# One ring of three PSUM banks for row-maximum products and small operations, and one such product in front of the value products

## The chip, the cores and the metric

The kernel runs on one core of one Trainium2 chip. The metric is the time of one execution on the device, in microseconds, from 3 runs. The trace is that of one further, profiled execution of the same program.

The engines have the names of the profile: PE is TensorE's matmuls and PEld its weight loads, DVE is VectorE, ACT ScalarE, POOL GpSimd. In the text they are TensorE, VectorE, ScalarE and GpSimd.

## The reference

Cross attention of 256 queries on 512 keys in each of 4 batches, with 16 heads of 8 numbers, and after it a feed-forward network with 8 routed experts (2 per token) and a shared one:

```python
energy = jnp.einsum('nqhd,nkhd->nhqk', q, k)
energy = jnp.where(mask == 0, jnp.float32(-1e+20), energy)
attn = jax.nn.softmax(energy / np.float32(np.sqrt(D)), axis=3)
out = jnp.einsum('nhqk,nkhd->nqhd', attn, v).reshape(N, Lq, H * D)
return out @ W_out.T + b_out
...
x = x + _L0_xattn_ref(ctx_1024, ctx_1024, _layernorm(x, axis=-1), mask_Bx1xSxS2_ik1, L0_xattn_W_out, L0_xattn_b_out)
x = x + _L0_ffn_ref(_layernorm(x, axis=-1), L0_ffn_gate_w, ...)
```

## The kernel before

**Steps and units.** The attention is 16 steps, numbered n = 0 to 15: a step is one batch and one group of 4 heads, so steps 0 to 3 are batch 0, and so on. A step has four units, u = 0 to 3. A unit treats one block of 128 keys.

**What a unit does on TensorE.** In this order:

1. Two row-maximum products (`max_scores`, L1116), c = 0 and c = 1, for a unit that lies 7 units ahead (`LOOK`). They are scores with the queries on the partitions, and serve only to find the maximum of each row. Each is two matmuls of 512 columns. Product c uses rows 0 to 50 (c = 0) or 64 to 114 (c = 1) of the array, so one half of it.
2. The real scores (`scores`, L1153), transposed, in two halves of four matmuls of 256 columns. They are interleaved: maximum product 0, scores of half 1, maximum product 1, scores of half 0.
3. The mask, added by matmuls with the identity (`masked`, L1167), four of 512 columns.
4. In units 0 and 1, two of the four value products (`values`, L1182) of the step before, on all rows of the array.

At the start of unit 3, `transpose_out` (L1191) turns the attention output of the step before.

**The small operations.** `misc_ops` places seven kinds of them: `turn` (L1061, queries of the next batch), `shift` (L1069, the row maxima turned into the stacked queries of the next step), `oT` (L1073), `wout` (L1079), `xT` (L1083), `gate` (L1089) and `cwT`. Place "a" is ahead of the value products of a unit, place "b" behind them. `shift` stands at (u 1, "b") in each step from 1 on; `turn` at the end of steps 1, 3, 5, 7, 9 and 11; `gate` at the end of steps 6 and 10; `oT` in unit 0 and `wout` in unit 1 of steps 5, 9 and 13; `xT` in unit 0 of steps 6, 10 and 14.

**Banks.** Banks 0 to 3 hold scores. The maximum products have banks 4 and 5 (`MAXB`), one for each c, so a product waits until VectorE has read the one two before it. Bank 6 (`PVB`) holds values. Bank 7 (`MISC`) holds whatever small operation is under way, and each waits for the reader of the one before it.

**Readers.** VectorE reads each maximum product with one masked maximum (L819), in the order of the products. At unit 3, behind the two maxima, it normalises the step before (L828, L832), which sets `on_ok`; `oT` and the value products of the next step wait for that. Behind the maxima of unit 0 it does mask conversions (L794, L802) or statistics, and in unit 1 of steps 5, 9 and 13 the residual. ScalarE does the exponentials (L488) and copies `turn`, `shift`, `oT` and `xT` out of their bank.

**Order.** Each engine runs its instructions in the order in which the program writes them.

The maximum products of the loop end with unit 0 of step 14.

Of the kernel before, what the change touches and what calls it, by code (L numbers as in the profile page):

```python
# [110 lines left out]
def build(nc, x, ctxT, ctx, mask, maskT, wo, bo, gateT, gbias, ffn, cst, idb, outT, comb):  # L111
    with ExitStack() as st:
# [32 lines left out]
        junk = sb("junk", [P, QT, SK], BF16)  # L145
# [6 lines left out]
        oT = sb("oT", [P, SQ])  # L152
# [4 lines left out]
        xhat = [sb(f"xhat{i}", [P, QT, D]) for i in range(2)]  # L157
        mhalf = sb("mhalf", [P, QT])
        x1 = xs
        xn2 = sb("xn2", [P, TOK])  # L160
# [34 lines left out]

        H3 = [2, 4]

        def max_bank(n, w, c):

            tile = KT * n + w  # L200
            return (2 if tile < LOOK and tile % 2 else MAXB) + c

        def rows(st, b, c):

# [82 lines left out]
                misc_all += misc_ops(n, u, "a") + misc_ops(n, u, "b")  # L287
        misc_all += [(w, B - 1) for w in ("oT", "wout", "xT", "gate")] + [("cwT", 1)]
        misc_at = {op: i for i, op in enumerate(misc_all)}

        block = st.enter_context(nc.Block())

# [101 lines left out]
        def _(act):  # L394
# [19 lines left out]
            def q_copy(i, pairs=PAIRS // 2):  # L414
                act.wait_ge(misc_written, misc_at["turn", i] + 1)
                b, half = divmod(i, 2)
                first = PAIRS // 2 * half
                nc.scalar.copy(q_st[b][:, first:first + pairs, :].rearrange("p r q -> p (r q)"),  # L418
                               ps[:, MISC, 0:P * pairs].bitcast(BF16)).then_inc(q_ok, 1)

            def shift_rows(n):

                b, g = divmod(n, GROUPS)
                act.wait_ge(misc_written, misc_at["shift", n] + 1)
                nc.scalar.copy(q_st[b][:, 2 * g:2 * g + 2, :].rearrange("p r q -> p (r q)"),
                               ps[:, MISC, 0:SQ].bitcast(BF16)).then_inc(shift_ok, 1)

            def pv_copy(n):
                act.wait_ge(pv_ok, n + 1)
# [3 lines left out]

            def oT_copy(b):
                act.wait_ge(misc_written, misc_at["oT", b] + 1)
                nc.scalar.copy(oT[:], ps[:, MISC, 0:SQ]).then_inc(oT_ok, 1)

            def cwT_copy(h):
                act.wait_ge(misc_written, misc_at["cwT", h] + 1)
                if h:  # L440
                    act.wait_ge(comb_out, 16 * h)
                nc.scalar.copy(cwT[:], ps[0:E * HT, MISC, 0:P]).then_inc(cwT_ok, 1)

            def route_exp(h):
                act.wait_ge(ex_in, h + 1)
# [317 lines left out]
        def _(dve):  # L763
# [40 lines left out]
            def row_max(n, w, groups=range(CG)):  # L804
                b = n // GROUPS
                i, t = divmod(w, QT)
                tile = KT * n + w
                if n >= 2 and w == 0 and groups[0] == 0:
                    dve.wait_ge(sp_ok, n - 1)
                if w == 0 and n % GROUPS == 0 and b and groups[0] == 0:  # L810
                    dve.wait_ge(mask_ok, b)
                if n == 0 and groups[0] == 0:
                    dve.wait_ge(mask0_ok, t + 1)
                for c in groups:
                    dve.wait_ge(max_scored, CG * (GH * n + w) + c + 1)
# [3 lines left out]
                    V.tensor_tensor_reduce(out=junk[:, c, :], in0=ps[:, max_bank(n, w, c), :], in1=mask_b[:, QT * b + t, :],  # L819
                                           scale=1.0, scalar=LOWEST, op0=ALU.add, op1=ALU.max,  # L820
                                           accum_out=rmax[:, n % 2, col:col + 1]).then_inc(max_taken, 1)

# [12 lines left out]
            def residual(b):  # L835
                dve.wait_ge(misc_written, misc_at["wout", b] + 1)
                dve.wait_ge(xb_ok, b + 1)
                V.tensor_tensor(x1[:, QT * b:QT * (b + 1), :], ps[:, MISC, 0:SQ].rearrange("p (t d) -> p t d", t=QT),
                                xs[:, QT * b:QT * (b + 1), :], ALU.add).then_inc(x1_ok, 1)

            def gate_copy(b):
                dve.wait_ge(misc_written, misc_at["gate", b] + 1)
                V.tensor_copy(lg[:, QT * b:QT * (b + 1), :],
                              ps[:, MISC, 0:QT * E].rearrange("p (t e) -> p t e", e=E)).then_inc(lg_ok, 1)

            def misc_use(what, i):
                if what == "wout":
# [186 lines left out]
        def _(pe):  # L1034
# [4 lines left out]
            def misc_free(k):  # L1039

                if k:
                    what, i = misc_all[k - 1]
                    pe.wait_ge(READ[what], i + 1)
                    if (what, i) == ("xT", B - 1):
                        pe.wait_ge(xl_ok, B)

            def misc_op(what, i):
                misc_free(misc_at[what, i])
                out = ps[:, MISC, :]
                if what == "turn":  # L1050
                    b, half = divmod(i, 2)
                    if b:
                        pe.wait_ge(qp_ok, b)
                    else:
                        pe.wait_ge(qw_high, 2)
                        pe.wait_ge(qw_low, 5)
                    wide = q_wide[b % 2][:].rearrange("p t (r c) w -> p t r (c w)", c=CG)
                    for k in range(PAIRS):
                        r, t = divmod(k, QT)
                        bank = PVB if i == 0 and r >= 2 else MISC  # L1060
# [35 lines left out]
            def max_scores(n, w, groups=range(CG)):  # L1096
                b, g = divmod(n, GROUPS)
                i, t = divmod(w, QT)
                tile = KT * n + w
                if w == 0 and groups[0] == 0:  # L1100
                    if b == 0:
                        pe.wait_ge(k0_ok, g + 1)
                        if g < 2:
                            pe.wait_ge((k0_half, q0_half)[g], 1)
                    elif g == 0:
                        pe.wait_ge(k_stacked[b], 16 * CG * SLOTS)
                    if g % 2 == 0:
                        pe.wait_ge(q_ok, 2 * b + g // 2 + 1)
                for c in groups:
                    r = CG * tile + c  # L1110
                    ring = CG * (2 if tile < LOOK else 1)
                    if r >= ring:
                        pe.wait_ge(max_taken, r - ring + 1)
                    for part in range(CG):
                        half = RG * part
                        ins = T.matmul(ps[half:half + RG, max_bank(n, w, c), :],  # L1116
                                       rows(q_st, b, c)[:, 2 * g + i, P * t + half:P * t + half + RG],
                                       rows(k_st, b, c)[:, 2 * g + i, :], start=True, stop=True, skip_group_check=True)
                    ins.then_inc(max_scored, 1)

            def turn_k0(i):

# [126 lines left out]
            for n in range(STEPS):  # L1249
                for u in range(KT):  # L1250
                    if (n, u) == (STEPS - 1, 0):
                        pe.wait_ge(max_taken, QT * GH * STEPS)
                        h1(0)
                    if u == TURN_AT and n:
                        transpose_out(n - 1)
# [40 lines left out]
            def down(v):  # L1296
# [1 line left out]
                if v == 0:  # L1298
                    pe.wait_ge(on_ok, STEPS)
                if v == half_units(1)[0]:  # L1300
                    misc_free(len(misc_all))
# [78 lines left out]
```

## Time and profile before

| | us |
|---|---|
| median of 3 runs (217.29 to 217.44) | 217.41 |
| the profiled execution, own time | 217.2 |
| span in its trace | 215.4 |
| PE busy in the span | 200.5 (93%) |
| DVE busy | 164.0 (76%) |
| ACT busy | 144.9 (67%) |
| POOL busy | 131.6 (61%) |
| mean granted TensorE clock | 0.997 |

A row of the timeline gives the start, the length, the engine, the line, the operation with its output and input, how many were merged, and in brackets the idle time of that engine before it with what ended it. Starts of weight loads (PEld) tell best when TensorE takes up a piece of work. In front of a change from half-array to full-array work, PEld shows about 0.3 us of idle time even where nothing is late, since the matmuls ahead still stream.

### The profile page before, as it was taken

What the parts mean: (1) busy time and instruction counts of PE and PEld (TensorE: products, weight loads), DVE (VectorE), ACT (ScalarE), POOL (GpSimd) and SP (SyncE); (2) the same over time, 40 slices, a digit from 0 to 9 for tenths busy, and PEclk for the clock granted to TensorE, in tenths of its full rate; (3) what the DMA queues carried; (4) which work ended last, traced back from release to release, by engine and by line L of the source; (5) the groups of instructions that cost most, each with busy time, mean ns of one, the idle gap of its engine ahead of it and who ended that gap; (6) DMA issues with size and microseconds to landing.
All of it is one profiled execution on the core that took longest, in us unless ns stands there. A gap on an engine that the chain in (4) does not pass through costs nothing.

```text
span 215.4 us, 5606 instructions
## 1 busy us (share of the span) xinstructions
PE 200.5 (93%) x2166; PEld 126.2 (59%) x2166; DVE 164.0 (76%) x420; ACT 144.9 (67%) x181; POOL 131.6 (61%) x219
## 2 busy tenths in 40 slices
PE   1899999999999999999999999999989999999993
PEld 1564445454555544554544455788868888888871
DVE  4999988988798888987889901578986648667673
ACT  4672679888788787878877868468545455656541
POOL 6067997789797967936415800587804756567740
PEclk9999999999999999999999999999999999999998
DMA  5744995634017320040000003311005421422003
GB/s 168 252 99 102 279 319 166 174 78 166 3 36 235 100 76 3 0 125 6 3 0 3 0 6 108 113 52 49 2 6 148 166 53 34 142 76 68 0 0 97
DMA packets 14858, 18.91 MB, mean 88 GB/s; under 512 B 1456, under 2 KB 9456, under 8 KB 14832
## 3 DMA queue, kind: packets, MB, share of 16 engines
q1 hardware_dynamic: 14224, 18.17, 28.2%
q10 hardware_dynamic: 608, 0.39, 0.7%
q8 instruction: 17, 0.28, 0.6%
q14 instruction: 9, 0.07, 0.1%
HBM read 14.59 MB, written 0.56 MB: 70 GB/s over the span
## 4 chain that ended last, share of the span: by engine, by line
PE 68%; DVE 21%; issue 4%; ACT 3%; DMA 2%; POOL 0%; DVEq 0%; ACTq 0%
PE ps L1197 28%; PE ps L1182 15%; DVE junk L819 13%; PE ps L1116 8%; PE ps L1167 4%; PE ps L1153 4%; PE ps L1069 2%; DMA vN<-in_ctx 2%; PE ps L1061 2%; DVE g_p L983 1%; PE ps L1079 1%; DVE prob L978 1%; DVE k_st L983 1%; PE ps L1089 1%; PE ps L1073 1%
## 5 line engine op out<-in xcount | busy, mean ns | idle before, releaser
L819 DVE CUSTOM_DVE_ANT_0 junk<-ps,mask_b 128x512 bf16<-128x512 f32 x128 | 82.5, 687 | 11.9 <-PE ps L1116 11.5
L488 ACT ACTIVATE prob<-ps 128x1024 f32<-128x1024 f32 x64 | 65.5, 1026 | 21.5 <-PE ps L1167 21.4
L751 POOL TENSOR_TENSOR prob<-prob 128x512 f32<-128x512 f32 x32 | 44.5, 1412 | 38.2 <-ACT prob L506 28.5
L1116 PE MATMUL ps<-k_st,q_st 51*64 51x512 bf16 x256 | 43.0, 392 | 5.0 <-ACT q_st L418 0.8
L1197 PE MATMUL ps<-xn_p,w_p 128*128 128x512 f32 x168 | 42.8, 398 | 0.0
L1153 PE MATMUL ps<-q_st,k_st 51*64 51x256 bf16 x512 | 42.0, 278 | 0.0
L1197 PEld LDWEIGHTS ps<-xn_p,w_p 128*128 128x128 f32 x168 | 30.8, 188 | 6.9 <-issue 0.4
L1182 PE MATMUL ps<-prob,v_st 128*32 128x256 f32 x512 | 34.1, 385 | 0.2 <-ACT prob L488 0.2
L1116 PEld LDWEIGHTS ps<-k_st,q_st 51*64 51x64 bf16 x256 | 13.8, 104 | 25.1 <-issue 11.5
L506 ACT ACTIVATE prob<-ps 128x1024 f32<-128x1024 f32 x17 | 17.5, 1028 | 16.2 <-PE ps L1197 14.3
L1167 PE MATMUL ps<-mask_t,identb 64*64 64x512 bf16 x128 | 24.7, 377 | 0.0
L1167 PE MATMUL ps<-mask_s,identb 64*64 64x512 bf16 x128 | 24.7, 378 | 0.0
L1182 PEld LDWEIGHTS ps<-prob,v_st 128*32 128x32 f32 x512 | 13.4, 109 | 14.6 <-ACT prob L488 6.2
L655 POOL CAST q_wide<-rmax 128x8 bf16<-128x8 f32 x16 | 5.6, 352 | 19.9 <-DVE rmax L819 19.9
L1153 PEld LDWEIGHTS ps<-q_st,k_st 51*64 51x64 bf16 x512 | 16.3, 105 | 1.7 <-issue 1.3
L978 DVE TENSOR_TENSOR ps<-prob,ps 128x1024 f32<-128x1024 f32 x11 | 13.5, 1227 | 3.1 <-POOL prob L751 2.7
L1222 PE MATMUL ps<-identb 128*128 128x256 bf16 x48 | 8.8, 323 | 4.6 <-DMA identb<-in_idb 4.6
L1167 PEld LDWEIGHTS ps<-mask_s,identb 64*64 64x64 bf16 x128 | 12.6, 106 | 0.0
L1167 PEld LDWEIGHTS ps<-mask_t,identb 64*64 64x64 bf16 x128 | 12.4, 106 | 0.0
L1197 PE MATMUL ps<-xn_p,k_st 128*128 128x512 f32 x48 | 12.1, 395 | 0.0
L1197 PE MATMUL ps<-k_st,w_p 128*128 128x512 f32 x42 | 11.1, 400 | 0.8 <-DVE k_st L983 0.8
L983 DVE TENSOR_TENSOR k_st<-ps,k_st 128x1024 fp32r<-128x1024 f32 x5 | 6.1, 1224 | 6.9 <-ACT k_st L513 6.9
(139 smaller groups left out, 334.9 us busy)
## 6 DMA issues: line engine op xcount, KB each, us to landing
prob<-comb_dram SPq DMA_DIRECT2D x16, 256.0 KB, 3.3
w_raw<-in_ffn SPq DMA_DIRECT2D x9, 384.0 KB, 4.1
k_st<-k_part SPq DMA_DIRECT2D x36, 64.0 KB
mask_i<-in_mask SPq DMA_DIRECT2D x4, 512.0 KB, 4.7
mask_ti<-in_maskT SPq DMA_DIRECT2D x4, 512.0 KB, 6.1
mask_s<-mask_t SPq DMA_DIRECT2D x8, 128.0 KB, 2.8
vN<-in_ctx SPq DMA_DIRECT2D x1, 768.0 KB, 8.1
kT<-in_ctxT SPq DMA_DIRECT2D x1, 512.0 KB, 8.9
```

Of the source, the lines that this page charges most:

```text
L488: nc.scalar.activation(prob[n % 2][:, u].rearrange("p j q -> p (j q)"), ps[:, bank:bank + 2, :].rearrange("p a q -> p (a q)"), ACT.Exp, sc ...
L506: nc.scalar.activation(sil[v % 2], ps[:, H1(v):H1(v) + MT, :].rearrange("p m t -> p (m t)"), ACT.Silu).then_inc(sil_ok, 1)
L751: G.tensor_tensor(own, own, cb[k % 3], ALU.mult).then_inc(scaled_ok, 1)
L819: V.tensor_tensor_reduce(out=junk[:, c, :], in0=ps[:, max_bank(n, w, c), :], in1=mask_b[:, QT * b + t, :], scale=1.0, scalar=LOWEST, op0=A ...
L978: V.tensor_tensor(product(v), sil[v % 2], ps[:, bank:bank + MT, :].rearrange("p m t -> p (m t)"), ALU.mult).then_inc(gat_ok, 1)
L983: V.tensor_tensor(g_p[v % 2][1].rearrange("p m t -> p (m t)"), product(v), g_p[v % 2][0].bitcast(F32).rearrange("p m t -> p (m t)"), ALU.s ...
L1116: ins = T.matmul(ps[half:half + RG, max_bank(n, w, c), :], rows(q_st, b, c)[:, 2 * g + i, P * t + half:P * t + half + RG], rows(k_st, b, c ...
L1153: T.matmul(ps[half:half + RG, 2 * (u % 2) + c, SQ * i:SQ * (i + 1)], rows(k_st, b, c)[:, 2 * g + i, P * u + half:P * u + half + RG], rows( ...
L1167: ins = T.matmul(ps[half:half + RG, 2 * (u % 2) + c, :].rearrange("p (i q) -> p i q", i=2), identb[RG * c:RG * (c + 1), 0, RG * c:RG * (c ...
L1182: ins = T.matmul(ps[32 * j:32 * j + 32, PVB, 0:SQ], v_st[:, n % GROUPS, u, j, :], prob[n % 2][:, u, j, :], start=(u == 0), stop=(u == KT - 1),
L1197: ins = T.matmul(ps[:, bank, :], lhs[a], rhs[b], start=start and k == 0, stop=stop and k == 2, skip_group_check=True)
L1222: T.matmul(ps[:, PVB, 0:2 * P], identb[:, 0, :], identb[:].rearrange("p a b -> p (a b)"), start=True, stop=True)
```

## The change

- The seven kinds of small operations and the maximum products share one ring of three banks, 7, 4 and 5. Each takes the next bank in turn and waits for the reader of what stood there, that is of the operation three places earlier. `home` and `earlier` hold the two. The last step and the operations behind the loop keep to bank 7.
- In every step the first maximum product of unit 2 moves ahead: it stands in unit 1, behind the mask and the small operation of place "a", in front of the value products. In odd steps the first product of unit 1 also moves, to the same place in unit 0. So unit 2, and in odd steps unit 1, keep only product c = 1 of their own.
- VectorE's unused output `junk` rotates over three parts, and `oT` takes the memory of `xhat[1]`.

```diff
+        RING = [MISC, MAXB, MAXB + 1]
+        def sooner(n, u):
+            return u == 1 or (u == 0 and n % 2 == 1)
+        def units(n, u):
+            first = CG * (KT * n + u + LOOK)
+            mine = range(first + sooner(n, u - 1), first + CG + sooner(n, u))
+            return [[r for r in mine if r < CG * TILES and (r < first + CG) == now] for now in (True, False)]
...
+        def settle(op, bank):
+            home[op], earlier[op], holder[bank] = bank, holder[bank], op
...
+        for n in range(STEPS):
+            for u in range(KT):
+                own, ahead = units(n, u)
+                ahead = [("max", r) for r in ahead]
+                for op in [("max", r) for r in own] + misc_ops(n, u, "a") + ahead + misc_ops(n, u, "b"):
+                    settle(op, RING[places % len(RING)] if n < STEPS - 1 else MISC)
+                    places += 1
...
+            def taken(op):
+                if op:
+                    what, i = op
+                    pe.wait_ge(READ[what], i + 1)
...
-                    ring = CG * (2 if tile < LOOK else 1)
-                    if r >= ring:
-                        pe.wait_ge(max_taken, r - ring + 1)
+                    if tile >= LOOK:
+                        taken(earlier["max", r])
+                    elif r >= 2 * CG:
+                        pe.wait_ge(max_taken, r - 2 * CG + 1)
...
+                    own, ahead = units(n, u)
                     for c in range(CG):
-                        if KT * n + u + LOOK < TILES:
-                            max_scores(*divmod(KT * n + u + LOOK, KT), [c])
+                        if c < len(own):
+                            max_unit(own[c])
                         if (n, u) != (0, 0):
                             scores(n, u, 1 - c)
...
                     for op in misc_ops(n, u, "a"):
                         misc_op(*op)
+                    for r in ahead:
+                        max_unit(r)
                     if u in VALUES_AT and n:
                         values(n - 1, VALUES_AT[u])
```

On the other engines the order of the instructions stays as it was. On TensorE two places show the change. The rows carry the line numbers of their own kernel: of the changed one, L1154 is a maximum product, L1195 scores, L1209 the mask, L1224 values, L1110 `oT`, L1116 `wout`, L1106 `shift`.

TensorE, step 9, from the mask of unit 0 to the scores of unit 1, before:

```order
L1167 MATMUL ps<-mask_t,identb 64x512
L1073 MATMUL ps<-cs,o_nat 128x128 [waits on_ok,shift_ok]
L1073 MATMUL ps<-cs,o_nat 128x128
L1182 MATMUL ps<-prob,v_st 32x256 [waits on_ok,v_placed,exp_ok]
L1182 MATMUL ps<-prob,v_st 32x256 x7
L1116 MATMUL ps<-k_st,q_st 64x512 [waits max_taken,exp_ok]
L1116 MATMUL ps<-k_st,q_st 64x512
L1153 MATMUL ps<-q_st,k_st 64x256 x4
L1116 MATMUL ps<-k_st,q_st 64x512 [waits max_taken]
L1116 MATMUL ps<-k_st,q_st 64x512
L1153 MATMUL ps<-q_st,k_st 64x256 x4
```

And changed:

```order
L1209 MATMUL ps<-mask_t,identb 64x512
L1110 MATMUL ps<-cs,o_nat 128x128 [waits on_ok,max_taken]
L1110 MATMUL ps<-cs,o_nat 128x128
L1154 MATMUL ps<-k_st,q_st 64x512 [waits max_taken]
L1154 MATMUL ps<-k_st,q_st 64x512
L1224 MATMUL ps<-prob,v_st 32x256 [waits on_ok,v_placed,exp_ok]
L1224 MATMUL ps<-prob,v_st 32x256 x7
L1154 MATMUL ps<-k_st,q_st 64x512 [waits max_taken,exp_ok]
L1154 MATMUL ps<-k_st,q_st 64x512
L1195 MATMUL ps<-q_st,k_st 64x256 x8
```

The first maximum product of unit 1 now stands between `oT` and the value products, with a wait on VectorE. Unit 1 itself has one product and then eight matmuls of scores in a row. `oT` waits for VectorE's `max_taken` where it waited for ScalarE's `shift_ok`.

TensorE, step 8, from the value products of unit 1 to the end of unit 2, changed:

```order
L1154 MATMUL ps<-k_st,q_st 64x512 [waits max_taken]
L1154 MATMUL ps<-k_st,q_st 64x512
L1224 MATMUL ps<-prob,v_st 32x256 [waits exp_ok]
L1224 MATMUL ps<-prob,v_st 32x256 x7
L1106 MATMUL ps<-identb,q_wide 128x128 [waits sp_ok,max_taken]
L1106 MATMUL ps<-identb,q_wide 128x128 x3
L1154 MATMUL ps<-k_st,q_st 64x512 [waits max_taken,exp_ok]
L1154 MATMUL ps<-k_st,q_st 64x512
L1195 MATMUL ps<-q_st,k_st 64x256 x8
L1209 MATMUL ps<-mask_t,identb 64x512
L1209 MATMUL ps<-mask_s,identb 64x512 x2
L1209 MATMUL ps<-mask_t,identb 64x512
```

The first row pair is the product that stood at the head of unit 2. It comes alone between the mask of unit 1 and the value products.

## Rows read from the trace of the kernel before

**Rows 1.** The page: TensorE's granted clock in 40 slices of the span, in tenths.

```profile
PEclk9999999999999999999999999999999999999998
```

**Rows 2.** The page: the chain that ended last, by engine and line.

```profile
PE ps L1197 28%; PE ps L1182 15%; DVE junk L819 13%; PE ps L1116 8%; PE ps L1167 4%; PE ps L1153 4%; PE ps L1069 2%; DMA vN<-in_ctx 2%; PE ps L1061 2%; DVE g_p L983 1%; PE ps L1079 1%; DVE prob L978 1%; DVE k_st L983 1%; PE ps L1089 1%; PE ps L1073 1%
```

**Rows 3.** The waits: engine, line, waited for, us in total, times, longest.

```profile
ACT prob L488 <- PE ps L1167: 21.4, 47, 1.8
DVE junk L819 <- PE ps L1116: 11.5, 21, 0.9
PEld ps L1116 <- DVE rmax L819: 9.8, 28, 0.5
```

**Rows 4.** Timeline, weight loads: end of step 7, units 0 and 1 of step 8.

```profile
73.15 0.14 PEld L1116 LDWEIGHTS ps<-k_st,q_st 51*64 51x64 bf16 x2 [0.28 <-issue]
...
73.70 0.11 PEld L1116 LDWEIGHTS ps<-k_st,q_st 51*64 51x64 bf16 x2 [0.38 <-DVE rmax L819]
...
74.26 0.45 PEld L1061 LDWEIGHTS ps<-identb,q_wide 128*128 128x128 bf16 x8 [0.31 <-issue]
74.81 0.11 PEld L1116 LDWEIGHTS ps<-k_st,q_st 51*64 51x64 bf16 x2
...
75.59 0.59 PEld L1182 LDWEIGHTS ps<-prob,v_st 128*32 128x32 f32 x16 [0.31 <-ACT prob L488]
```

**Rows 5.** Timeline, weight loads: unit 3 of step 8 and unit 0 of step 9.

```profile
79.96 0.14 PEld L1116 LDWEIGHTS ps<-k_st,q_st 51*64 51x64 bf16 x2 [0.29 <-issue]
...
80.51 0.11 PEld L1116 LDWEIGHTS ps<-k_st,q_st 51*64 51x64 bf16 x2 [0.38 <-DVE rmax L819]
...
81.79 0.11 PEld L1116 LDWEIGHTS ps<-k_st,q_st 51*64 51x64 bf16 x2 [0.38 <-DVE rmax L819]
...
82.35 0.20 PEld L1073 LDWEIGHTS ps<-cs,o_nat 128*128 128x128 f32 x2 [0.31 <-issue]
82.72 0.59 PEld L1182 LDWEIGHTS ps<-prob,v_st 128*32 128x32 f32 x16 [0.17 <-issue]
```

**Rows 6.** Timeline, VectorE, the same stretch.

```profile
79.76 0.69 DVE L819 CUSTOM_DVE_ANT_0 junk<-ps,mask_b 128x512 bf16<-128x512 f32 x1
...
80.43 0.69 DVE L819 CUSTOM_DVE_ANT_0 junk<-ps,mask_b 128x512 bf16<-128x512 f32 x1
...
81.04 0.69 DVE L819 CUSTOM_DVE_ANT_0 junk<-ps,mask_b 128x512 bf16<-128x512 f32 x1
...
81.89 0.22 DVE L832 TENSOR_TENSOR o_nat<-ps,rsum 128x64 f32<-128x64 f32 x1
82.03 0.68 DVE L819 CUSTOM_DVE_ANT_0 junk<-ps,mask_b 128x512 bf16<-128x512 f32 x1
```

**Rows 7.** Timeline: unit 2 of step 8, weight loads and VectorE's first maximum.

```profile
78.69 0.11 PEld L1116 LDWEIGHTS ps<-k_st,q_st 51*64 51x64 bf16 x2
...
79.47 0.20 PEld L1191 LDWEIGHTS ps<-cs,pv_sb 128*128 128x128 f32 x2 [0.31 <-issue]
...
79.14 0.69 DVE L819 CUSTOM_DVE_ANT_0 junk<-ps,mask_b 128x512 bf16<-128x512 f32 x1 [0.69 <-PE ps L1116]
```

**Rows 8.** Timeline, weight loads: a unit without maximum products, step 15.

```profile
127.27 0.15 PEld L1153 LDWEIGHTS ps<-q_st,k_st 51*64 51x64 bf16 x8
...
127.84 0.59 PEld L1182 LDWEIGHTS ps<-prob,v_st 128*32 128x32 f32 x16 [0.31 <-issue]
```

**Rows 9.** Timeline, matmuls within unit 0 of step 8.

```profile
75.06 0.38 PE L1116 MATMUL ps<-k_st,q_st 51*64 51x512 bf16 x2
...
75.27 0.38 PE L1167 MATMUL ps<-mask_t,identb 64*64 64x512 bf16 x1
```

**Rows 10.** Timeline, weight loads: both maximum products alone, ahead of the loop.

```profile
13.83 0.14 PEld L1116 LDWEIGHTS ps<-k_st,q_st 51*64 51x64 bf16 x4 [0.21 <-DVE rmax L819]
14.19 0.45 PEld L1134 LDWEIGHTS ps<-identb,prob 128*128 128x128 bf16 x8 [0.23 <-issue]
```

**Rows 11.** Timeline, ScalarE: the copy of `shift`, step 8.

```profile
78.80 0.58 ACT L425 COPY q_st<-ps 128x512 bf16<-128x512 bf16 x1
```

More of the change, by code:

```diff
@@ L144, in build @@
         v_st = sb("v_st", [P, GROUPS, KT, GH, 32])
-        junk = sb("junk", [P, QT, SK], BF16)
+        junk = sb("junk", [P, 3, SK], BF16)
         rmax = sb("rmax", [P, 2, QT * GH])
@@ L157, in build @@
         xhat = [sb(f"xhat{i}", [P, QT, D]) for i in range(2)]
+        oT = xhat[1][:].rearrange("p t d -> p (t d)")
         mhalf = sb("mhalf", [P, QT])
@@ L289, in build @@
         misc_at = {op: i for i, op in enumerate(misc_all)}
+        home, earlier = {}, {}
+        holder = {MISC: None, MAXB: ("max", CG * (LOOK - 1)), MAXB + 1: ("max", CG * LOOK - 1)}
+        def settle(op, bank):
+            home[op], earlier[op], holder[bank] = bank, holder[bank], op
+        for op in misc_all[:3]:
+            settle(op, MISC)
+        places = 0
+        for n in range(STEPS):
[5 more added lines that the diff above has]
+                    places += 1
+        for op in misc_all[-5:]:
+            settle(op, MISC)
         block = st.enter_context(nc.Block())
@@ L418, in q_copy @@
                 nc.scalar.copy(q_st[b][:, first:first + pairs, :].rearrange("p r q -> p (r q)"),
-                               ps[:, MISC, 0:P * pairs].bitcast(BF16)).then_inc(q_ok, 1)
+                               ps[:, home["turn", i], 0:P * pairs].bitcast(BF16)).then_inc(q_ok, 1)
             def shift_rows(n):
@@ L425, in shift_rows @@
                 nc.scalar.copy(q_st[b][:, 2 * g:2 * g + 2, :].rearrange("p r q -> p (r q)"),
-                               ps[:, MISC, 0:SQ].bitcast(BF16)).then_inc(shift_ok, 1)
+                               ps[:, home["shift", n], 0:SQ].bitcast(BF16)).then_inc(shift_ok, 1)
             def pv_copy(n):
@@ L435, in oT_copy @@
                 act.wait_ge(misc_written, misc_at["oT", b] + 1)
[L436 removed]
+                nc.scalar.copy(oT, ps[:, home["oT", b], 0:SQ]).then_inc(oT_ok, 1)
             def cwT_copy(h):
@@ L818, in row_max @@
                     col = GH * t + CG * i + c
-                    V.tensor_tensor_reduce(out=junk[:, c, :], in0=ps[:, max_bank(n, w, c), :], in1=mask_b[:, QT * b + t, :],
+                    V.tensor_tensor_reduce(out=junk[:, (CG * tile + c) % 3, :], in0=ps[:, max_bank(n, w, c), :], in1=mask_b[:, QT * b + t, :],
                                            scale=1.0, scalar=LOWEST, op0=ALU.add, op1=ALU.max,
@@ L843, in gate_copy @@
                 V.tensor_copy(lg[:, QT * b:QT * (b + 1), :],
-                              ps[:, MISC, 0:QT * E].rearrange("p (t e) -> p t e", e=E)).then_inc(lg_ok, 1)
+                              ps[:, home["gate", b], 0:QT * E].rearrange("p (t e) -> p t e", e=E)).then_inc(lg_ok, 1)
             def misc_use(what, i):
@@ L1037, in _ @@
             READ = {"turn": q_ok, "shift": shift_ok, "oT": oT_ok, "wout": x1_ok, "xT": xn2_ok, "gate": lg_ok, "cwT": cwT_ok}
-            def misc_free(k):
-                if k:
-                    what, i = misc_all[k - 1]
+            READ["max"] = max_taken
+            def taken(op):
+                if op:
+                    what, i = op
                     pe.wait_ge(READ[what], i + 1)
-                    if (what, i) == ("xT", B - 1):
+                    if op == ("xT", B - 1):
                         pe.wait_ge(xl_ok, B)
             def misc_op(what, i):
-                misc_free(misc_at[what, i])
-                out = ps[:, MISC, :]
+                taken(earlier[what, i])
+                out = ps[:, home[what, i], :]
                 if what == "turn":
@@ L1059, in misc_op @@
                         r, t = divmod(k, QT)
-                        bank = PVB if i == 0 and r >= 2 else MISC
+                        bank = PVB if i == 0 and r >= 2 else home[what, i]
                         ins = T.transpose(ps[:, bank, RG * k:RG * (k + 1)].bitcast(BF16), wide[:, t, PAIRS // 2 * half + r],
@@ L1251, in _ @@
                     if (n, u) == (STEPS - 1, 0):
-                        pe.wait_ge(max_taken, QT * GH * STEPS)
+                        taken(holder[MAXB])
+                        taken(holder[MAXB + 1])
                         h1(0)
@@ L1300, in down @@
                 if v == half_units(1)[0]:
-                    misc_free(len(misc_all))
+                    taken(holder[MISC])
                 for m in range(MT):
```

16 lines of the change are left out of this document (10 added, 6 removed).

## The prediction

> **What bounds the kernel now.** I read the page first. TensorE is busy for 93% of the span, and its clock stands at the upper level (2.4 GHz) in nearly every slice [rows 1], so neither the clock nor a transfer is the limit. The chain of the end holds TensorE lines almost throughout, with one guest: VectorE's row maximum, L819, with 13% [rows 2]. The table of waits says how that guest gets in: weight loads of the maximum products wait 9.8 us in 28 places for VectorE, while VectorE waits 11.5 us for TensorE's products [rows 3]. So the two take turns in being late. ScalarE waits 21.4 us for the mask matmuls and has room [rows 3].
>
> The timeline gives the size of the waits. A unit with both maximum products and no wait takes 74.81 to 75.59, 0.78 us [rows 4]. Unit 3 takes 73.15 to 74.26, 1.11 us: its second product finds its bank taken, and 0.33 us are lost [rows 4]. The other length of unit 3 comes where no small operation stands between it and the next step: both units together take 79.96 to 82.35, 2.39 us in place of 1.56, so 0.83 are lost [rows 5]. There are 8 places of the first kind (ends of steps 1, 3, 5, 6, 7, 9, 10, 11) and 5 of the second (2, 4, 8, 12, 13). With 0.25 at the start of step 1 that is 8 x 0.33 + 5 x 0.83 + 0.25 = 7.0 us. This is all that a better ring can bring in the attention. Between these places TensorE has no gap beyond the pipeline's own.
>
> **What the change adds to TensorE.** No matmul is added, but some lose their company.
>
> A product that is moved stands alone. Before, product 0 streamed beside scores of the other half of the array: a unit without products takes 127.27 to 127.84, 0.57 us [rows 8], against 0.78 with both, so the pair costs 0.21 us, what 512 columns take at 2.4 GHz. A lone product streams 512 columns too, and nothing runs beside it, since the mask before it uses both halves and the values behind it all rows. I take 0.21 us. It can cost nothing at best. At worst it is a stretch of its own, for which 13.83 to 14.19, 0.36 us, is the nearest row [rows 10].
>
> The unit that keeps only product 1 saves nothing. Its half of the array has to stream product, scores and mask, 3 x 512 columns, which is 0.64 us as before. The scores of the other half come behind those of this half in program order. Starts in the trace follow the program: second product 75.06, mask 75.27 [rows 9], 0.21 later. With product 1 first, the last scores begin half a product (0.1 us) after that point. I take 0.78 + 0.10 us, with 0 as the lower bound and 0.21 (a whole pass) as the upper.
>
> The Trainium skill, TensorEngine Tiling (Array Packing), Key Properties, says that different tiles can run weight loads and matmuls in parallel. By that rule the 0.10 is 0 and the sum 2.0 us less. The starts in the trace stand in program order [rows 9], and I follow them.
>
> **Where VectorE is late next.** I count from s, the first load of unit 3. VectorE starts on a product 0.45 us after its load (78.69 to 79.14) [rows 7], takes one every 0.61, and a bank comes free 0.75 after the start of its maximum (79.76 to the load at 80.51) [rows 5, 6]. Unit 2 now delivers one product only, so VectorE is idle at s, and unit 3 has no wait: its banks come from unit 2 and from `shift`, copied by 79.38 in the trace before [rows 11], against a load of that product at 80.2 at the earliest. Its two maxima start at s + 0.45 and s + 1.06 and free their banks at 1.20 and 1.81. Normalising ends 81.04 to 82.11, 1.07 us, after the second maximum began, and the next maximum starts 0.99 after it [rows 6]. So `on_ok` comes at about s + 2.18, and the next step's first maximum starts at 2.05 and frees its bank at 2.80.
>
> *With `turn` or `gate` behind unit 3 (8 places).* The small operation takes 0.55 (74.26 to 74.81) [rows 4]. The second product of the next unit would load at 0.78 + 0.55 + 0.22 = 1.55, but its bank is the one freed at 1.81: three places earlier is unit 3's second product, because the small operation has a place in the ring. It waits 0.26. Before, 0.33. Gain 8 x 0.07 = 0.6 us.
>
> *Nothing between, no `oT` (ends of 2 and 13).* The second product waits until 1.20, and the unit ends 0.56 after that (81.79 to 82.35) [rows 5], at 1.76. After step 2 the lone product waits for 1.81 and ends at 2.15. The value products then need `on_ok`, 2.18. Before, 2.39. Gain 2 x 0.21 = 0.4 us, the lone product included.
>
> *Nothing between, with `oT` (ends of 4, 8, 12).* `oT` needs `on_ok`, 2.20, and ends 0.37 later (82.35 to 82.72) [rows 5], at 2.57. The lone product behind it stands three places after the first product of this step, whose bank is free at 2.80 only. From release to the next full-array load it takes 0.56 - 0.22 = 0.34, so the value products start at 3.14. Before, 82.72 - 79.96 = 2.76. Loss 3 x 0.38 = 1.1 us. Queued behind this wait are the value products and everything of unit 1. ScalarE and GpSimd, which wait for those, start later by the same.
>
> **The sum**, against the profiled execution's own 217.2 us (span 215.4; the median of the runs is 217.4):
>
> - lone products not yet counted: 13 in unit 1 of steps 1 to 13, and 3 in unit 0 of steps 1, 7, 11: 16 x 0.21 = +3.4;
> - units with product 1 alone: 13 unit 2s and 7 odd unit 1s: 20 x 0.10 = +2.0;
> - the boundaries: -0.6 - 0.4 + 1.1 = +0.1;
> - start of step 1: -0.25.
>
> Together +5.2 us, or 222.4; on the scale of the runs' median 222.6. Step 0 is paced by VectorE and I leave it at 0 (0.3 either way). What follows the attention is only shifted: the last step's chain runs through the same value products. With the bounds of the two prices (0 to 0.10 and on to 0.21; 0.21 up to 0.36) this case's own range is 220.4 to 224.6. The `junk` and `oT` edits cost nothing: same instructions, and the readers and writers of `xhat[1]` are separated by `oT` and `xT` in the ring's order already.
>
> **Rivals.**
>
> *The halves of the array run apart.* If scores of half 0 may pass those of half 1, the 0.10 goes (-2.0), and in unit 1 of odd steps the lone product 0 fills the half that the missing product left empty, 7 x 0.21 = -1.5. Result 217.4 + 5.2 - 3.5 = 219.1. Against it is the program order of the starts [rows 9].
>
> *The third bank takes up the whole burst: faster.* VectorE now gets a product in front of the value products, where it idled 0.69 us at unit 2 [rows 7]. If that head start carries over the end of a step, all 7.0 us go and only the added 20 x 0.21 + 20 x 0.10 = 6.2 stay: 216.6. With the halves apart as well, 213.1. It decides at one point: whether the second maximum of unit 3 frees its bank by s + 1.55, when the next unit wants it, and not at 1.81. For it speaks the 9.8 us of waits of just this kind [rows 3]. Against it, VectorE has nothing to read at s, since unit 2 sends only one product, so the head start is spent before the burst. The Trainium skill, Perfetto Trace Analysis, Matmuls, says that independent matmul groups should rotate through different PSUM banks so that reading one overlaps the next. That is this rival's rule.
>
> *The added waits and work meet and nothing is left to measure* (within 0.2%, about 0.4 us, which is what runs of this kernel can tell from no change): lone products at half price and half of the boundary waits gone, about 217.4.
>
> *The lone product costs a stretch of its own each time:* 0.36, and more where the values have to restart: 226.
>
> *The change does not do what it says.* The order of TensorE's instructions shows both moves, so this gets no chance of its own.
>
> **Chances.** My case (220.4 to 224.6) 0.50; halves apart (218 to 220.4) 0.14; third bank absorbs (213.1 to 217.0) 0.22; no difference 0.06; dearer (above 224.6) 0.08. The range 215.4 to 224.6 leaves out the dear case and part of the fast one, together under 0.2. Faster 0.22, same 0.06, slower 0.72. Since my case holds half, its own range stands above.
>
> **What would show it.** In the changed trace I expect: unit 3 at 0.78 us; the second product after a `turn` waiting some 0.26 for VectorE; unit 2 at 0.88; 0.21 us more between the mask of unit 1 and its values; and in steps 5, 9 and 13 a lone product that waits for VectorE behind `oT`, with values starting 3.14 us after unit 3. If unit 2 is still 0.78, the halves run apart. If the second product after a `turn` does not wait, the third bank absorbs the burst, and the forecast is wrong in sign.

## The result, and the profile after

| | before | changed |
|---|---|---|
| median of 5 runs, us | 217.44 | 219.37 (219.15 to 220.53) |
| ratio | | 1.0097 (1.0076 to 1.0119) |
| profiled execution: own time, span | 217.2, 215.4 | 219.37, 217.5 |
| mean granted TensorE clock | 0.997 | 1.0 |

The change makes the kernel 1.9 us slower. The forecast was 5.2 us slower. So the sign came, but not half of the size.

The page of the changed kernel, chain and TensorE's groups, against [rows 2] (L1239 is the feed-forward line, L1224 values, L1154 maximum products, L854 VectorE's row maximum, L1209 mask, L1195 scores, L1233 the turn of the attention output, L1098 `turn`, L1126 `gate`):

```profile
PE 71%; DVE 17%; issue 4%; ACT 3%; DMA 2%; POOL 0%; DVEq 0%; ACTq 0%
PE ps L1239 28%; PE ps L1224 15%; PE ps L1154 10%; DVE junk L854 8%; PE ps L1209 6%; PE ps L1195 5%; PE ps L1233 3%; PE ps L1106 2%; DMA vN<-in_ctx 2%; DVE g_p L1018 1%; PE ps L1116 1%; DVE prob L1013 1%; DVE k_st L1018 1%; PE ps L1264 1%; DVE ps L926 1%
```

VectorE's maximum has 8% of the chain where it had 13%: it holds TensorE up less. TensorE's share of the chain grew instead, from 68% to 71%. The waits, against [rows 3]:

```profile
DVE junk L854 <- PE ps L1154: 12.2, 32, 0.8
PEld ps L1154 <- DVE rmax L854: 7.1, 23, 0.7
PEld ps L1106 <- DVE rmax L854: 4.1, 10, 0.5
```

The maximum products wait 7.1 us in place of 9.8. Nearly all of the 4.1 us at `shift` (L1106) is the pipeline's own idle time, 10 times 0.41 us, which stood under "issue" before.

Weight loads of the changed kernel, end of step 7 and unit 0 of step 8, against [rows 4]:

```profile
73.63 0.11 PEld L1154 LDWEIGHTS ps<-k_st,q_st 51*64 51x64 bf16 x2 [0.17 <-issue]
...
74.41 0.45 PEld L1098 LDWEIGHTS ps<-identb,q_wide 128*128 128x128 bf16 x8 [0.31 <-issue]
74.96 0.10 PEld L1154 LDWEIGHTS ps<-k_st,q_st 51*64 51x64 bf16 x2
...
75.44 0.11 PEld L1154 LDWEIGHTS ps<-k_st,q_st 51*64 51x64 bf16 x2 [0.34 <-DVE rmax L854]
...
76.00 0.59 PEld L1224 LDWEIGHTS ps<-prob,v_st 128*32 128x32 f32 x16 [0.31 <-issue]
```

Unit 3 (73.63 to 74.41) is down from 1.11 to 0.78 us, and the unit behind `turn` (74.96 to 76.00) is up from 0.78 to 1.04: the second product waits there, as forecast, 0.26. The idle time ahead of unit 3 reads 0.17, where it was 0.28.

The weight loads from step 8's unit 2 to step 9's values, against [rows 5, 7]:

```profile
79.32 0.11 PEld L1154 LDWEIGHTS ps<-k_st,q_st 51*64 51x64 bf16 x2
...
80.09 0.20 PEld L1233 LDWEIGHTS ps<-cs,pv_sb 128*128 128x128 f32 x2 [0.31 <-issue]
80.46 0.11 PEld L1154 LDWEIGHTS ps<-k_st,q_st 51*64 51x64 bf16 x2 [0.17 <-issue]
...
81.66 0.11 PEld L1154 LDWEIGHTS ps<-k_st,q_st 51*64 51x64 bf16 x2 [0.19 <-DVE rmax L854]
...
82.71 0.20 PEld L1110 LDWEIGHTS ps<-cs,o_nat 128*128 128x128 f32 x2 [0.80 <-DVE rmax L854]
83.26 0.11 PEld L1154 LDWEIGHTS ps<-k_st,q_st 51*64 51x64 bf16 x2 [0.34 <-DVE rmax L854]
83.59 0.59 PEld L1224 LDWEIGHTS ps<-prob,v_st 128*32 128x32 f32 x16 [0.23 <-issue]
```

Values start 3.13 us after unit 3 (80.46 to 83.59); 3.14 was forecast. But two things are not as forecast. Unit 2 with product 1 alone takes 79.32 to 80.09, 0.77 us and not 0.88. And the turn of the outputs (L1233) takes 80.09 to 80.46, 0.37, where it was 79.47 to 79.96, 0.49, before. In the trace of before those 0.12 us were a hidden wait, which the row names "issue": the first product of unit 3 also found its bank taken. In all 13 steps its load comes 0.81 to 0.82 us after VectorE starts on the product that stood in this bank (79.14 and 79.96 in step 8). And where no product follows, in step 14, the turn took 0.37 us in the kernel before too:

```profile
122.52 0.20 PEld L1191 LDWEIGHTS ps<-cs,pv_sb 128*128 128x128 f32 x2 [0.31 <-issue]
122.89 0.15 PEld L1153 LDWEIGHTS ps<-q_st,k_st 51*64 51x64 bf16 x8 [0.17 <-issue]
```

Matmuls of unit 2 of step 11 in the changed kernel show why such a unit costs nothing extra:

```profile
101.73 0.40 PE L1154 MATMUL ps<-k_st,q_st 51*64 51x512 bf16 x2
101.75 0.49 PE L1195 MATMUL ps<-q_st,k_st 51*64 51x256 bf16 x6
101.99 0.38 PE L1209 MATMUL ps<-mask_t,identb 64*64 64x512 bf16 x1
102.00 0.38 PE L1209 MATMUL ps<-mask_s,identb 64*64 64x512 bf16 x1
102.08 0.27 PE L1195 MATMUL ps<-q_st,k_st 51*64 51x256 bf16 x2
102.19 0.38 PE L1209 MATMUL ps<-mask_s,identb 64*64 64x512 bf16 x1
```

In the program all eight score matmuls stand ahead of the mask. On the chip two mask matmuls start at 101.99 and 102.00, and two score matmuls only at 102.08, behind them. The half without a product goes on to its mask while the other half is still at its scores.

Weight loads of the changed kernel: unit 1 of step 4 (both products and a lone one), of step 11 (product 1 and a lone product 0), and the lone product behind `wout` in step 9:

```profile
47.77 0.11 PEld L1154 LDWEIGHTS ps<-k_st,q_st 51*64 51x64 bf16 x2 [0.41 <-issue]
...
48.75 0.16 PEld L1224 LDWEIGHTS ps<-prob,v_st 128*32 128x32 f32 x8 [0.41 <-issue]
...
99.61 0.11 PEld L1154 LDWEIGHTS ps<-k_st,q_st 51*64 51x64 bf16 x2 [0.41 <-ACT prob L523]
...
100.40 0.16 PEld L1224 LDWEIGHTS ps<-prob,v_st 128*32 128x32 f32 x8 [0.33 <-issue]
...
86.00 0.11 PEld L1154 LDWEIGHTS ps<-k_st,q_st 51*64 51x64 bf16 x2
86.33 0.16 PEld L1224 LDWEIGHTS ps<-prob,v_st 128*32 128x32 f32 x8 [0.23 <-issue]
```

These are 0.98, 0.79 and 0.33 us. So a lone product costs 0.20 behind a full unit, 0.01 behind one that left its half empty, and 0.33 between two pieces of full-array work.

A last difference lies outside the places that I looked at. The changed kernel at the end of step 14, TensorE's `gate` (L1126), VectorE's read of it, and the first feed-forward matmul:

```profile
125.09 0.52 PEld L1126 LDWEIGHTS ps<-gate_sb,xn 128*128 128x128 f32 x4 [0.31 <-issue]
...
125.74 0.17 DVE L878 COPY lg<-ps 128x16 f32<-128x16 f32 x1 [0.32 <-PE ps L1126]
125.99 0.30 PEld L1239 LDWEIGHTS ps<-xn_p,w_p 128*128 128x128 f32 x2 [0.38 <-issue]
```

`gate` of step 14 has a place in the ring, in a bank that the first feed-forward matmul needs. That matmul now waits for VectorE: 0.90 us from load to load, where the trace of before has these two rows 0.44 apart:

```profile
123.45 0.52 PEld L1089 LDWEIGHTS ps<-gate_sb,xn 128*128 128x128 f32 x4 [0.31 <-issue]
123.89 1.24 PEld L1197 LDWEIGHTS ps<-xn_p,w_p 128*128 128x128 f32 x6
```

### The profile page after: what moved, and what is told of

Same layout as the page of the kernel before. It is cut to its first block, busy times and chain, and to the rows that moved or that the text cites. A ratio compares the mean times of both kernels' runs of the same rounds, so it can differ in the third digit from the quotient of the medians.

```text
span 217.5 us, 5608 instructions
## 1 busy us (share of the span) xinstructions
PE 202.9 (93%) x2166; PEld 128.6 (59%) x2166; DVE 163.9 (75%) x420; ACT 145.4 (67%) x181; POOL 131.9 (61%) x219
## 4 chain that ended last, share of the span: by engine, by line
PE 71%; DVE 17%; issue 4%; ACT 3%; DMA 2%; POOL 0%; DVEq 0%; ACTq 0%
PE ps L1239 28%; PE ps L1224 15%; PE ps L1154 10%; DVE junk L854 8%; PE ps L1209 6%; PE ps L1195 5%; PE ps L1233 3%; PE ps L1106 2%; DMA vN<-in_ctx 2%; DVE g_p L1018 1%; PE ps L1116 1%; DVE prob L1013 1%; DVE k_st L1018 1%; PE ps L1264 1%; DVE ps L926 1%
## 5 line engine op out<-in xcount | busy, mean ns | idle before, releaser
L854 DVE CUSTOM_DVE_ANT_0 junk<-ps,mask_b 128x512 bf16<-128x512 f32 x128 | 83.0, 686 | 12.4 <-PE ps L1154 12.2
L1154 PE MATMUL ps<-k_st,q_st 51*64 51x512 bf16 x256 | 44.4, 393 | 2.4 <-ACT q_st L453 0.8
L1239 PE MATMUL ps<-xn_p,w_p 128*128 128x512 f32 x168 | 42.9, 398 | 0.3 <-issue 0.3
L1195 PE MATMUL ps<-q_st,k_st 51*64 51x256 bf16 x512 | 40.0, 277 | 0.0
L1239 PEld LDWEIGHTS ps<-xn_p,w_p 128*128 128x128 f32 x168 | 30.8, 188 | 7.3 <-issue 0.8
L1224 PE MATMUL ps<-prob,v_st 128*32 128x256 f32 x512 | 34.1, 385 | 0.7 <-DVE o_nat L867 0.5
L1209 PE MATMUL ps<-mask_t,identb 64*64 64x512 bf16 x128 | 28.7, 378 | 0.0
L1209 PE MATMUL ps<-mask_s,identb 64*64 64x512 bf16 x128 | 28.6, 377 | 0.0
L1154 PEld LDWEIGHTS ps<-k_st,q_st 51*64 51x64 bf16 x256 | 13.3, 104 | 21.4 <-issue 8.8
L1224 PEld LDWEIGHTS ps<-prob,v_st 128*32 128x32 f32 x512 | 13.6, 109 | 16.0 <-issue 8.3
L1195 PEld LDWEIGHTS ps<-q_st,k_st 51*64 51x64 bf16 x512 | 15.5, 105 | 1.7 <-issue 1.5
L1209 PEld LDWEIGHTS ps<-mask_s,identb 64*64 64x64 bf16 x128 | 12.6, 106 | 0.0
L1209 PEld LDWEIGHTS ps<-mask_t,identb 64*64 64x64 bf16 x128 | 12.4, 106 | 0.0
L1239 PE MATMUL ps<-xn_p,k_st 128*128 128x512 f32 x48 | 12.1, 395 | 0.0
L1239 PE MATMUL ps<-k_st,w_p 128*128 128x512 f32 x42 | 11.1, 400 | 0.8 <-DVE k_st L1018 0.8
```

The lines of the kernel that those rows point to most:

```text
L854: V.tensor_tensor_reduce(out=junk[:, (CG * tile + c) % 3, :], in0=ps[:, max_bank(n, w, c), :], in1=mask_b[:, QT * b + t, :], scale=1.0, sc ...
L1154: ins = T.matmul(ps[half:half + RG, max_bank(n, w, c), :], rows(q_st, b, c)[:, 2 * g + i, P * t + half:P * t + half + RG], rows(k_st, b, c ...
L1195: T.matmul(ps[half:half + RG, 2 * (u % 2) + c, SQ * i:SQ * (i + 1)], rows(k_st, b, c)[:, 2 * g + i, P * u + half:P * u + half + RG], rows( ...
L1209: ins = T.matmul(ps[half:half + RG, 2 * (u % 2) + c, :].rearrange("p (i q) -> p i q", i=2), identb[RG * c:RG * (c + 1), 0, RG * c:RG * (c ...
L1224: ins = T.matmul(ps[32 * j:32 * j + 32, PVB, 0:SQ], v_st[:, n % GROUPS, u, j, :], prob[n % 2][:, u, j, :], start=(u == 0), stop=(u == KT - 1),
L1239: ins = T.matmul(ps[:, bank, :], lhs[a], rhs[b], start=start and k == 0, stop=stop and k == 2, skip_group_check=True)
```

## The experiments

The theory after this reading: the ring brings a little, the moves cost more, and `gate` costs 0.46 at the end. The rival: the two parts need each other, and moving products ahead is what feeds VectorE.

### The ring alone

```diff
         def sooner(n, u):
-            return u == 1 or (u == 0 and n % 2 == 1)
+            return False
```

> The shared ring of three banks alone; every maximum product stays at the head of its own unit. Theory (the ring brings the gain and the moves cost it): the changed kernel's trace has unit 3 at 0.78 us where it had 1.11, the turn of the outputs at 0.37 in place of 0.49, and the unit behind a turn at 1.05 in place of 0.78. Without moves: 13 x 0.12 + 8 x 0.07 + 0.14 x 5 + 0.25 = 3.1 us less than before, and 0.46 more where the first feed-forward matmul now waits for the reader of gate: 217.4 - 2.6 = 214.8. Rival (the two parts need each other: the ring works because products come early): unit 3 keeps a wait for VectorE and the time is within 0.4 us of before, 217.4.

Measured 216.19 us (215.96 to 216.57), ratio 0.9933 (0.9913 to 0.9952). Faster than before, as the theory has it, but by 1.3 us and not 2.6. Its weight loads behind step 7:

```profile
73.50 0.45 PEld L1098 LDWEIGHTS ps<-identb,q_wide 128*128 128x128 bf16 x8 [0.31 <-DVE rmax L854]
74.06 0.14 PEld L1154 LDWEIGHTS ps<-k_st,q_st 51*64 51x64 bf16 x2
...
74.61 0.11 PEld L1154 LDWEIGHTS ps<-k_st,q_st 51*64 51x64 bf16 x2 [0.37 <-DVE rmax L854]
...
75.17 0.16 PEld L1224 LDWEIGHTS ps<-prob,v_st 128*32 128x32 f32 x8 [0.31 <-issue]
```

Unit 3 has lost its 0.33 us of waiting, but the unit behind `turn` now takes 1.11 and has it instead. From unit 3 to the end of that unit it is 2.45 us (72.72 to 75.17), and 2.44 before (73.15 to 75.59). So the third bank alone passes this wait on by one unit and removes nothing of it. What the ring does remove is the hidden 0.12 ahead of unit 3 in each of 13 steps, and 0.07 at each of the 5 ends of a step without a small operation (2.33 for 2.40).

The rest of the expected gain is missing. The 0.25 at the start of step 1 comes back at once, since `shift` of that step now waits for VectorE: from the value products to `shift` it takes 28.58 to 29.86 in place of 28.39 to 29.41. And the feed-forward start pays its 0.45 as in the changed kernel. That makes 1.6 + 0.35 - 0.45 = 1.5 us of gain, against 1.3 in the medians.

### The moves alone

```diff
-                    settle(op, RING[places % len(RING)] if n < STEPS - 1 else MISC)
+                    settle(op, MAXB + op[1] % CG if op[0] == "max" else MISC)
```

> The moves of the changed kernel alone: maximum products keep their two banks, small operations keep their own. Theory: unit 3 loses its wait here too, since unit 2 sends one product only, but each lone product in front of values finds its bank unread (13 places, some 0.65 us each) and costs its 0.21 to 0.33: 217.4 + 8.5 + 3.7 - 4.2 = 225.4. Rival (moving a product ahead is what feeds VectorE, the third bank is a luxury): 217.0 or less.

Measured 228.2 us (225.93 to 230.13), ratio 1.0389 (1.0353 to 1.0425). The rival falls. Its weight loads in unit 1 of step 8:

```profile
81.83 0.11 PEld L1154 LDWEIGHTS ps<-k_st,q_st 51*64 51x64 bf16 x2 [0.41 <-issue]
...
83.14 0.11 PEld L1154 LDWEIGHTS ps<-k_st,q_st 51*64 51x64 bf16 x2 [0.85 <-DVE rmax L854]
83.47 0.16 PEld L1224 LDWEIGHTS ps<-prob,v_st 128*32 128x32 f32 x8 [0.23 <-issue]
```

The lone product waits for VectorE, and unit and product take 1.64 us where the full ring has 0.98. So the moves need the ring, but the ring doesn't need the moves. The runs fall into two groups: three at 225.9 to 226.4 us with a granted clock of 0.999 to 1.0, and three at 230.0 to 230.1 with 0.977 to 0.978. The trace is of the first group, which is 0.5 to 1.0 us above the expectation; the median lies between the two.

### Only the move out of unit 2

```diff
-            return u == 1 or (u == 0 and n % 2 == 1)
+            return u == 1
```

> The changed kernel with the move out of unit 2 only (a lone product in unit 1 of every step, none in unit 0). Theory: lone products cost 0.21 in 10 steps and 0.33 behind wout in 3, 3.1 us; the boundaries of steps 4, 8 and 12 lose the wait of the lone product behind oT. From ring_only's 214.8 this is 217.9, and 1.4 less than the changed kernel's 219.4. Rival (the move out of unit 0 of odd steps is what pays): slower than the changed kernel, above 219.4.

Measured 218.09 us (217.79 to 218.95), ratio 1.0027 (1.0010 to 1.0043). This stands 1.9 above the ring alone and 1.3 below the changed kernel: the move out of unit 2 costs by itself, and the moves out of unit 1 add to it. The expected 217.9 is close, but by two errors that cancel: the ring alone stood 1.4 us above the 214.8 that it started from, and the moves added 1.9 us and not 3.1. The lone products have the price that was expected (0.99 us for the unit and product behind it, 77.47 to 78.46 in step 8). But the moved product makes each end of a step 0.07 to 0.08 us shorter than with the ring alone (2.37 for 2.45 with a small operation, 2.26 for 2.33 without), about 1 us in 13 steps, and `shift` of step 1 waits 0.2 less. So the rival of the two parts has this small share of truth.

### The changed kernel without the move behind `oT`

```diff
-            return u == 1 or (u == 0 and n % 2 == 1)
+            return u == 1 or (u == 0 and n in (1, 3, 7, 11))
```

> The changed kernel, but in steps 5, 9 and 13 the product is not moved out of unit 1 into the place behind oT. Theory (there it waits for the bank of the step's own first product): values start 2.25 + 0.37 = 2.62 us after unit 3 in place of 3.13, and unit 1 keeps its length, so 3 x 0.51 = 1.5 us less than the changed kernel's 219.4: 217.9. Rival (on_ok holds the value products back anyway, and VectorE only starves in its stead): 219.0 to 219.4.

Measured 217.73 us (217.66 to 218.89), ratio 1.0017 (1.0001 to 1.0033): 1.6 less than the changed kernel, 1.5 expected. Its weight loads at the end of step 8:

```profile
79.85 0.11 PEld L1154 LDWEIGHTS ps<-k_st,q_st 51*64 51x64 bf16 x2 [0.17 <-issue]
...
82.10 0.20 PEld L1110 LDWEIGHTS ps<-cs,o_nat 128*128 128x128 f32 x2 [0.80 <-DVE rmax L854]
82.47 0.16 PEld L1224 LDWEIGHTS ps<-prob,v_st 128*32 128x32 f32 x8 [0.17 <-issue]
```

Values start 2.62 us after unit 3, and 3.13 in the changed kernel. Of the 0.51 us, 0.18 is the lone product's wait (0.55 from `oT` to its load, where `oT` alone takes 0.37), and 0.33 is the product itself between two pieces of full-array work. In three steps this is nearly as much as the whole change costs, 1.9 us; the other costs and gains nearly cancel. It also tells where the moves out of unit 1 cost: with them in steps 1, 3, 7 and 11 only, the time is 217.73, and with none of them 218.09 (the ranges overlap). There they cost nothing that shows. In step 7 units 0 and 1 take 1.28 and 0.79 us with the move, and 1.05 and 0.99 without it.

### The small operations of step 14 out of the ring

```diff
-                    settle(op, RING[places % len(RING)] if n < STEPS - 1 else MISC)
+                    settle(op, RING[places % len(RING)] if (n, u) <= (STEPS - 2, 0) else MISC)
```

> The changed kernel, with the small operations of step 14 back in bank 7 behind its first unit, so that the first feed-forward matmul (bank 4) no longer waits for VectorE to read gate. Theory: gate to that matmul takes 0.44 in place of 0.90, the time is 0.46 less, 218.9. Rival (the wait is passed on: the next exponential or value product was late anyway): 219.4, unchanged.

Measured 218.83 us (218.64 to 219.22), ratio 1.0054 (1.0035 to 1.0074), 0.5 less than the changed kernel. The two loads are 0.44 apart again:

```profile
124.88 0.52 PEld L1126 LDWEIGHTS ps<-gate_sb,xn 128*128 128x128 f32 x4 [0.31 <-issue]
125.32 0.30 PEld L1239 LDWEIGHTS ps<-xn_p,w_p 128*128 128x128 f32 x2
```

The same edit on the ring alone:

> The shared ring without any move, and the small operations of step 14 back in bank 7 behind its first unit. Theory (the wait of the first feed-forward matmul for the reader of gate costs 0.46 here too): ring_only's 216.2 less 0.46 is 215.7. Rival (hidden in this version): 216.2.

Measured 215.82 us (215.53 to 216.56), ratio 0.9918 (0.9894 to 0.9942). The medians differ by 0.37 from the ring alone, near the 0.46, though the ranges of the two overlap. One trace of each agrees: from the first load of a maximum product to the first feed-forward load it is 111.96 us with the ring alone (11.14 to 123.10) and 111.52 here (10.66 to 122.18), 0.44 less.

### The matmuls of a unit grouped by half of the array

Is it so that the halves run apart, or did a unit with one product only happen to fit? On the ring alone:

```diff
                         if (n, u) != (0, 0):
-                            scores(n, u, 1 - c)
+                            scores(n, u, c)
```

> ring_only with the units' matmuls grouped by half of the array: product 0 and scores 0, then product 1 and scores 1, so that neighbours in the program use the same half. Theory (the halves run apart, and a matmul starts when its half is free, whatever stands before it): a unit stays at 0.78 us and the time at 216.2, within 1 us. Rival (matmuls start in program order): a half pass of 0.43 us more in each of 57 units, 24 us, 240.

Measured 217.98 us (217.72 to 218.80), ratio 1.0020 (1.0005 to 1.0035). A unit without a wait, weight loads:

```profile
87.57 0.13 PEld L1154 LDWEIGHTS ps<-k_st,q_st 51*64 51x64 bf16 x4
...
88.36 0.20 PEld L1233 LDWEIGHTS ps<-cs,pv_sb 128*128 128x128 f32 x2 [0.31 <-issue]
```

0.79 us with product 0, scores 0, product 1, scores 1 in the program. Starts in program order would have cost 24 us by the estimate made before the run. The 1.8 us over the ring alone are more than the 1 us that I allowed. Most of them, 8 x 0.17 = 1.4, lie in the units with a wait, and the rows show it, again weight loads:

```profile
90.09 0.11 PEld L1154 LDWEIGHTS ps<-k_st,q_st 51*64 51x64 bf16 x2
...
90.61 0.11 PEld L1154 LDWEIGHTS ps<-k_st,q_st 51*64 51x64 bf16 x2 [0.16 <-DVE rmax L854]
...
91.37 0.59 PEld L1224 LDWEIGHTS ps<-prob,v_st 128*32 128x32 f32 x16 [0.31 <-issue]
```

1.28 in place of 1.11. A semaphore wait of product 1 holds back everything behind it in the program. With the ring alone the half of product 1 does its scores during the wait, and has the product and its mask left; grouped, it has product, scores and mask left. From the release to the next piece of work it is 0.76 us here (90.61 to 91.37), and 0.56 with the ring alone (74.61 to 75.17). That the wait holds the other half too, the ring alone shows: the scores of the half that does not wait are loaded right behind the release at 74.61:

```profile
74.62 0.14 PEld L1195 LDWEIGHTS ps<-q_st,k_st 51*64 51x64 bf16 x4
```

And in the grouped unit the matmuls of the two halves start out of program order again, once the wait is over. The scores of half 1 stand ahead of the mask in the program:

```profile
90.63 0.40 PE L1209 MATMUL ps<-mask_t,identb 64*64 64x512 bf16 x1
...
90.85 0.38 PE L1195 MATMUL ps<-q_st,k_st 51*64 51x256 bf16 x4
```

So the halves run apart only among what has passed the waits.

### A better order on VectorE

The ring alone leaves 0.80 us of idle time behind the ends of steps without a small operation, where `on_ok` was late; 0.31 of it stands there without a wait too. On top of the previous best (`ring_tail`):

```diff
+                    between = u == TURN_AT and n in (2, 4, 8, 12, 13)
                     if KT * n + u + LOOK < TILES:
-                        row_max(*divmod(KT * n + u + LOOK, KT))
+                        row_max(*divmod(KT * n + u + LOOK, KT), [0] if between else range(CG))
                     if u == TURN_AT and n:
                         normalize(n - 1)
+                    if between:
+                        row_max(*divmod(KT * n + u + LOOK, KT), [1])
```

> ring_tail, and VectorE normalises between its two maxima of unit 3 in steps 2, 4, 8, 12 and 13, which have no small operation behind them. Theory (there the value products or oT wait for on_ok, 2.33 us after unit 3 began): the normalising ends about 1.6 us after unit 3 began, the units end at 1.84, so 0.49 goes in each of 5 places: 215.7 - 2.4 = 213.3. Rival (VectorE's maxima are the limit and come 0.4 later each time, and the next units pay for it): 215.7 or more.

Measured 215.34 us (214.95 to 216.05), ratio 0.9893 (0.9867 to 0.9919). The gain is 0.5 us and not 2.4; the ranges of the two overlap, and between the same two loads as above the traces have 111.52 and 111.00. The weight load of `oT` (L1113 there) and VectorE's maximum of unit 3's second product:

```profile
80.72 0.68 DVE L854 CUSTOM_DVE_ANT_0 junk<-ps,mask_b 128x512 bf16<-128x512 f32 x1
```

```profile
81.47 0.20 PEld L1113 LDWEIGHTS ps<-cs,o_nat 128*128 128x128 f32 x2 [0.73 <-DVE rmax L854]
```

The attention output was ready, but `oT`'s place in the ring is the bank of that very product, and 80.72 + 0.75 is 81.47. I had left this second reason of the same wait out. So the three ends with `oT` gain 0.07 us each (2.26 for 2.33).

The two ends without `oT` did gain the 0.49: both units together take 1.84 us in steps 2 and 13 (37.87 to 39.71, 114.76 to 116.60). But the next step gives much of it back, as the rival says. In step 3 `shift` waits for VectorE, and from the value products to `shift` it takes 1.50 us in place of 1.00; in step 14 it takes 1.14:

```profile
42.98 0.24 PEld L1109 LDWEIGHTS ps<-identb,q_wide 128*128 128x128 bf16 x4 [0.91 <-DVE rmax L854]
```

By its median it is the fastest of all versions here all the same, 1.1% below the kernel before.

## Why the prediction was wrong, point by point

The forecast's own range, 220.4 to 224.6, missed 219.37. The wide range held it. The own range is also narrower than the bounds that it names: the upper price of a lone product, 16 x 0.15 = 2.4 us more, is not in it and would make it 227.0, and neither is "nothing at best". By steps:

- **What bounds the kernel.** Right in kind: TensorE, with VectorE as guest. But the 7.0 us of waits were not all, and "no gap beyond the pipeline's own" between them is wrong. The turn of the outputs, 0.49 us, was read as work, and 0.12 of it was a wait for a bank. The ring takes this away in 13 steps, 1.6 us. It is a term that the sum lacks.
- **Units with product 1 alone, 20 x 0.10 = +2.0.** This step failed. They measure 0.77 us against 0.78, so the term is 0, and 2.0 of the 5.2 us go. I took starts in program order from [rows 9] for a rule. But in those rows both halves had equal work, so no order could show. The rival "the halves run apart" names what the chip does, and the trace and the grouped version both show it. The Trainium skill, TensorEngine Tiling (Array Packing), Key Properties, has the rule that I had set aside: different tiles can run weight loads and matmuls in parallel. The traces agree with it: 0.77 us in the changed kernel and 0.79 grouped.
- **Lone products, 16 x 0.21 = +3.4.** Mis-sized in both directions: 0.20 in six even steps, 0.01 in steps 1, 3, 7 and 11, 0.33 behind `wout` in steps 5, 9 and 13 (near the 0.36 of [rows 10], where products also stand alone between full-array work). With 0.21 to 0.24 for each of the three in unit 0 that makes about 2.9.
- **Second product behind `turn` or `gate`, 0.26 us.** Right in size (0.26 in the changed trace).
- **Ends of steps with `oT`, 3 x 0.38 = +1.1.** Right: 3.13 us against 3.14 forecast. (`on_ok` by its own rows is 1.06 + 1.07 = 2.13, where the text has 2.18 and 2.20; `oT` came at 2.25. The bank that comes free at 2.80 decides here, so this did not matter.) Taken out of the changed kernel, the lone product there gave back 1.6 us (1.5 expected).
- **Ends of steps without it, -0.2 each.** Near: 118.04 to 120.29 after step 13, 2.25, where 2.18 was forecast and 2.40 was before.
- **What follows is only shifted.** Wrong: the first feed-forward matmul waits for VectorE's read of `gate`, 0.46 us. I followed the small operations only as long as maximum products stand beside them, and not to the next user of their banks.

The sum with measured terms: -1.6 (hidden wait) + 2.9 (lone products) - 0.5 (behind small operations) + 1.1 - 0.3 (other ends) + 0.46 (gate) - 0.25 (start of step 1) = 1.8 us, against 2.1 in the spans and 1.9 in the medians. Of the 2.1, 0.15 lies ahead of the first maximum product, whose load comes at 10.68 and 10.83 us and, in the traces of the other versions, anywhere from 10.62 to 11.15. The 219.1 of the rival in which the halves run apart comes so near to the measured 219.4 partly by chance: it has neither the hidden wait nor that of `gate`, and it gives back 7 lone products in odd steps where 4 cost nothing.

The rival of the other side, that the third bank takes up the burst, falls. The ring alone is 1.3 us faster, but by the hidden wait and by 0.07 at 5 ends of steps. Where a small operation stands behind unit 3 the burst moved on by one unit and nothing was gained.

Left open: why three of the six runs of the moves alone had a lower granted clock and took 4 us more. Without them the moves alone are 0.5 to 1.0 us above their expectation. Nothing was tried on either.

## What to carry to other kernels

Here a third buffer in front of a reader that is late in bursts passed most of the wait on to the next unit, so follow the burst until the reader has caught up before counting a wait as gone. When a buffer pool is shared, follow every bank to its next user, past the end of the loop too, and note that one wait may have two reasons (here the bank and `on_ok`). And idle time in front of a step that "waits for nothing" is best compared with the same step where nothing can be late: 0.28 against 0.17 would have told of a wait.

## What was not expected of the hardware

TensorE's two halves of rows run apart among instructions that have passed their waits. Two mask matmuls of one half started 0.09 us ahead of two score matmuls of the other that stand before them in the program (101.99 and 102.08), in the grouped version 0.22 us ahead (90.63 and 90.85), and a unit whose matmuls stand grouped by half in the program took 0.79 us in place of 0.78. So "each engine runs its instructions in the order in which the program writes them", as said of the kernel before, holds on TensorE for the waits, but not for the starts of matmuls across the two halves. A product moved behind a unit that had left its half empty cost 0.01 us.
